# Gates by tanh and a VectorE instruction, placed one by one among other tiles, in an attention layer with a gate

### Which function is being tuned?

```python
xn = layernorm(x)
q, k, v = heads((xn @ wq.T + bq) * D ** -0.5), heads(xn @ wk.T + bk), heads(xn @ wv.T + bv)
attn = softmax(q @ k.T + causal_mask)                  # in float32, then float16
s = merge(attn @ v) @ wo.T + bo
pooled = xn.reshape(..., 1024 // 64, 64).sum(axis=-2)
g = silu(xn @ weight.T + pooled @ disha)               # silu(z) = z * sigmoid(z)
out = x + s * g
```

### What does the change do?

Silu is computed as z/2 * (1 + tanh(z/2)): the gates' weight is halved when it is put together, ScalarE writes tanh of the tile to SBUF, and VectorE adds one and multiplies by the tile. The table set of tanh also holds the exponential; the set with the logarithm is loaded again only where the layer norm needs it. Gates are now fillers like the others and are counted in QUOTA, with eight tiles in stage 1 and twelve each in stages 2 and 3. The output's weight lies in two halves by columns: the first has a place of its own and is loaded at the start of stage 2, the second still takes the gates' weight's place behind the last gate. VectorE's inversion of the row sums comes in four pieces in the order (NRA, NRB, NRC, NRM), where it was three.

```diff
@@ fillers
+    def gates(a, b):
+        return [("G", tt, h) for tt in range(a, b) for h in range(2)]
     if tc == 3:
-        return (K[2] + K[3] + v1[:2] + K[4] + K[5] + K[6] + K[7] + v1[2:] +
-                [("O", tt, h) for tt in range(12) for h in range(2)])
+        return (K[2] + K[3] + v1[:2] + K[4] + K[5] + v1[2:] + K[6] + K[7] + gates(*GATED[3]) +
+                [("O", tt, h) for h in range(2) for tt in range(2)] +
+                [("O", tt, h) for tt in range(2, 12) for h in range(2)])
...
+    if tc:
+        a, b = GATED[tc]
+        for i, g in enumerate(gates(a, b)):
+            q[5 + 3 * i // (2 * (b - a))].append(g)
     return sum(q, [])
-QUOTA = [[24] * NPAIR, [24] * NPAIR, [28] * NPAIR, [52, 52, 26, 37, 37, 37, 36, 35]]
+QUOTA = [[24] * NPAIR, [32] * NPAIR, [40] * NPAIR, [48] * NPAIR]
+GATED = {1: (0, 4), 2: (4, 10), 3: (10, 16)}
-GATES = {(1, 5): (0, 1, 2), (1, 7): (3, 4, 5), (2, 2): (6, 7, 8), (2, 7): (9, 10, 11), (3, 1): (12, 13, 14, 15)}
@@ schedule: fill, tensor
-        if tiles[n][0] != "G":
-            given[0] += 1
+        given[0] += 1
...
+            if w == ("G", NTT - 1, 1):
+                order.append(("WO", 1))
...
+            if tc == 2 and p == 0 and us[0][1] == 0:
+                order.append(("WO", 0))
...
-        if can and given[0] < target[0] + AHEAD:
+        if can and (given[0] < target[0] + AHEAD or s_next[0] == len(bs)):
             fill()
@@ schedule: vector
-            for us, piece in ((0.78, "NRA"), (1.75, "NRB")) * (k // 8 in TURNED) + ((0.75, "NRM"),):
+            for us, piece in ((0.78, "NRA"), (0.98, "NRB"), (0.78, "NRC")) * (k // 8 in TURNED) + ((0.75, "NRM"),):
@@ build_program
-    wo = at("wo_sb", [NP, ECH, E], F16, o_weff)
+    wo0 = at("wo0", [NP, ECH, 512], F16)
+    wo1 = at("wo1", [NP, ECH, 512], F16, o_weff)
...
+    th = at("th", [NP, 512], F32)
@@ vector_program
+                        dve.tensor_scalar(D2[:], D2[:], 0.5, None, ALU.mult).then_inc(s_d2h, 1)
+                        dve.wait_ge(s_d2h, 1)
-                    dve.tensor_add(Weff[:, ec, c], wbuf[h][:], D2[:, c]).then_inc(s_weff, 1)
+                    dve.scalar_tensor_tensor(Weff[:, ec, c], wbuf[h][:], 0.5, D2[:, c], ALU.mult,
+                                             ALU.add).then_inc(s_weff, 1)
...
+                elif t[0] == "EV" and t[2] == "G":
+                    _, n, _, tt, h = t
+                    dve.wait_ge(s_th, nth[n] + 1)
+                    g = XG[:, tt, 4 * h:4 * h + 4, :].rearrange("p a b -> p (a b)")
+                    dve.scalar_tensor_tensor(g, th[:], 1.0, ps(n), ALU.add, ALU.mult).then_inc(s_ev["G"], 1)
@@ scalar_program
-                elif t[0] == "SILU":
-                    act.preload_act_table(AF.Silu)
-                elif t[0] == "EXP":
+                elif t[0] == "TANH":
+                    act.preload_act_table_set(TANH_SET)
+                elif t[0] == "LN":
                     act.preload_act_table_set(EXP_SET)
-                elif t[0] == "EV" and t[2] == "G":
-                    _, n, _, tt, h = t
+                elif t[0] == "TH":
+                    n = t[1]
                     act.wait_ge(s_tile, made(n))
-                    g = XG[:, tt, 4 * h:4 * h + 4, :].rearrange("p a b -> p (a b)")
-                    act.activation(g, ps(n), AF.Silu).then_inc(s_ev["G"], 1)
+                    if nth[n] >= 1:
+                        act.wait_ge(s_ev["G"], nth[n])
+                    act.activation(th[:], ps(n), AF.Tanh).then_inc(s_th, 1)
```

More of the change, by code:

```diff
@@ L19 @@
 EXP_SET = "natural_log_exp_and_others"
+TANH_SET = "exp_and_others"
 def batches():
@@ L110, in schedule @@
     cur, given, target = [None, 0], [0], [48.0]
-    burst, silu = [], [None]
+    table = ["LN"]
     banked = []
     left = {}
-    gates_left = []
     residuals = [(tt, h) for tt in range(12, 16) for h in range(2)]
@@ L120, in o_index @@
     def o_index(tt, h):
-        return 2 * tt + h
+        return 2 * tt + h if tt > 1 else 2 * h + tt
     mode = ["whole"]
@@ L137, in fill_ready @@
             return False
-        src = burst if burst and burst[0] == "now" else None
-        if src:
-            return len(src) > 1 and there(("WEFF", 15), 0.3)
         while queue and queue[0][0] in ("LN", "WEFF"):
@@ L149, in fill_ready @@
                   there(("T", w[1]), 0.2) and there(("WV", w[2])) if w[0] == "V" else
+                  there(("WEFF", 15), 0.3) if w[0] == "G" else
                   there(("T", 4 * w[1] + 3), 0.2) and there(("WQK", 8 * w[1] + w[2])) if w[0] in "KQ" else
-                  there(("NRM", w[1] // 4 * 8 + 7), 0.3) and there(("WO",)))
+                  there(("NRM", w[1] // 4 * 8 + 7), 0.3) and there(("WO", w[2])))
             if j == 0 and not ok and not s_next[0] and w[0] == "T" and done.get(("LNA", w[1]), NEVER) < clock[0] + 0.9:
@@ L154, in fill_ready @@
             if ok:
-                if j and w[0] != "O":
+                if j and w[0] not in "OG":
                     queue.insert(0, queue.pop(j))
@@ L173, in fill @@
         if cur[0] is None:
-            now_burst = burst and burst[0] == "now"
-            w = burst.pop(1) if now_burst else queue.pop(0)
+            w = queue.pop(0)
             cur[0], cur[1] = len(tiles), 0
@@ L191, in fill @@
                 done["WQK", 8 * w[1] + w[2] + 3] = clock[0] + 4.5
[L192 to L195, removed]
+            if w == ("G", NTT - 1, 1):
+                order.append(("WO", 1))
+                done["WO", 1] = clock[0] + 7.0
     def tensor():
[L198 to L204, removed]
         b = s_next[0]
@@ L225, in tensor @@
             target[0] += QUOTA[tc][p] * act[us[0][1] // 2] / sum(act)
+            if tc == 2 and p == 0 and us[0][1] == 0:
+                order.append(("WO", 0))
+                done["WO", 0] = clock[0] + 7.0
             if tc == 3 and p == 0 and us[0][1] == 0:
@@ L247, in tensor @@
                     done["sums", 8 * tc + p] = free["PE"]
-                    if (tc, p) in GATES:
-                        burst[:] = ["soon", 1 + (cur[0] is not None), GATES[tc, p]]
-                        gates_left[:] = [("G", tt, h) for tt in GATES[tc, p] for h in range(2)]
                 return
-        if can and given[0] < target[0] + AHEAD:
+        if can and (given[0] < target[0] + AHEAD or s_next[0] == len(bs)):
             fill()
     def scalar():
[L256 to L267, removed]
+        if evictions and tiles[evictions[0]][0] == "G" and ("TH", evictions[0]) not in done and there(("tile", evictions[0]), 0.2):
+            if table[0] != "TANH":
+                table[0] = "TANH"
+                take("ACT", 1.35, ("table",), "TANH")
+                return
+            n = evictions[0]
+            take("ACT", 0.62, ("TH", n), "TH", n)
             return
@@ L279, in scalar @@
             if there(("LNS", tt), 0.1) and ("LNR", tt) not in done:
+                if table[0] != "LN":
+                    table[0] = "LN"
+                    take("ACT", 1.35, ("table",), "LN")
+                    return
                 take("ACT", 0.6, ("LNR", tt), "LNR", tt)
@@ L286, in scalar @@
             return
-        if burst and gates_left and all(("LNK", k) in done or k // 8 in TURNED for k in sums) and e_next[0] == 2 * s_next[0]:
-            take("ACT", 1.35, ("silu",), "SILU")
-            silu[0] = "on"
     def vector():
-        if evictions and tiles[evictions[0]][0] != "G" and there(("tile", evictions[0]), 0.27):
+        if evictions and there(("tile", evictions[0]), 0.27):
             n = evictions[0]
             w = tiles[n]
-            ok = w[0] != "T" or w[1] >= 4
+            ok = w[0] != "T" and (w[0] != "G" or there(("TH", n), 0.15))
             if w[0] == "O":
@@ L402, in schedule @@
         clock[0] += 0.02
-        assert clock[0] < 2000, (s_next, v_next, e_next, queue[:3], cur, evictions, sums, burst, silu)
+        assert clock[0] < 2000, (s_next, v_next, e_next, queue[:3], cur, evictions, sums)
     last = [len(tiles) + i for i in range(8)]
@@ L413, in schedule @@
         order.append(("MM", n, 0, ECH - 1))
-    order += [("NRA", 31), ("NRB", 31), ("NRM", 31)]
+    order += [("NRA", 31), ("NRB", 31), ("NRC", 31), ("NRM", 31)]
     for n in last[:4]:
@@ L430, in build_program @@
     wv_d = nc.dram_tensor("wv", [2, NP, ECH, 512], F16, kind="ExternalInput").ap()
-    wo_d = nc.dram_tensor("wo", [NP, ECH, E], F16, kind="ExternalInput").ap()
+    wo_d = nc.dram_tensor("wo", [2, NP, ECH, 512], F16, kind="ExternalInput").ap()
     wT_d = nc.dram_tensor("wT", [E, E], F32, kind="ExternalInput").ap()
@@ L547, in build_program @@
         s_wv = [sem(f"s_wv{i}") for i in range(2)]
-        s_wo = sem("s_wo")
+        s_wo = [sem(f"s_wo{i}") for i in range(2)]
         s_wqk = [sem(f"s_wqk{i}") for i in range(3)]
@@ L557, in build_program @@
         s_dt = [sem(f"s_dt{i}") for i in range(2)]
-        s_tile, s_turned = sem("s_tile"), sem("s_turned")
```

(18 more changed lines are left out.)

### Where does the old version spend its time?

The page is one execution under the profiler, slowest core; times in us unless marked ns, Lnnn a source line. Parts: engine busy times, 40 slices in busy tenths (PEclk is TensorE's granted clock), DMA queues, the critical chain, the costliest instruction groups (busy, mean ns, idle before and its releaser), DMA issues.

```text
span 523.6 us, 19885 instructions; the slowest of 8 cores (519.8 to 523.6 us)
## 1 busy us (share of the span) xinstructions
PE 491.9 (94%) x7806; PEld 228.1 (44%) x7806; DVE 243.2 (46%) x435; ACT 349.6 (67%) x415; POOL 116.8 (22%) x157
## 2 busy tenths in 40 slices
PE   4999999999999899999899998999997899999995
PEld 3444444444454454445344434444553334443453
DVE  5465565686432604442043333123401766865655
ACT  3355567687647658882788885687649788887830
POOL 0034332323302102220011221020201422461226
PEclk9999999999999899999899999999999999999999
DMA  8995375297111120620101141011313123233214
GB/s 229 265 195 139 91 203 147 64 174 168 61 43 43 41 43 6 140 63 3 42 3 41 43 122 43 8 38 42 80 49 139 68 77 101 95 112 103 85 60 163
DMA packets 30057, 47.49 MB, mean 91 GB/s; under 512 B 14992, under 2 KB 14992, under 8 KB 29584
## 3 DMA queue, kind: packets, MB, share of 16 engines
q1 hardware_dynamic: 29968, 46.22, 32.2%
HBM read 34.67 MB, written 8.39 MB: 82 GB/s over the span
## 4 chain that ended last, share of the span: by engine, by line
PE 84%; issue 5%; ACT 5%; DVE 4%; DMA 1%; POOL 0%; SPq 0%; DVEq 0%; ACTq 0%; POOLq 0%
PE PSF L735 49%; PE PSS L747 15%; PE PSO L767 13%; PE PSO L780 5%; ACT PT L943 4%; DMA xfirst<-x 1%; DVE tS L884 1%; PE PSO L775 1%; PE PSS L735 1%; PE PSS L692 0%; DVE xS L891 0%; DVE xS L893 0%; DVE xS L890 0%; DVE rS L895 0%; DVE KT L837 0%
## 5 line engine op out<-in xcount | busy, mean ns | idle before, releaser
L943 ACT ACTIVATE PT<-PSS,neg 128x1024 f16<-128x1024 f32 (+1 forms) x320 | 297.9, 983 | 89.0 <-PE PSS L747 88.4
L970 POOL TENSOR_TENSOR PT<-PT,tri_sb 128x256 f16<-128x256 f16 x128 | 89.5, 710 | 387.9 <-ACT PT L943 384.6
L735 PE MATMUL PSF<-XG,wqk 128*32 128x512 f16 x2048 | 131.0, 382 | 0.4 <-issue 0.4
L747 PE MATMUL PSS<-QA,KT 64*128 64x512 f16 (+3 forms) x640 | 100.5, 352 | 11.2 <-ACT PT L943 9.8
L767 PE MATMUL PSO<-PT,Vp 128*32 128x512 f16 (+3 forms) x1280 | 91.5, 355 | 2.0 <-POOL PT L970 0.7
L735 PEld LDWEIGHTS PSF<-XG,wqk 128*32 128x32 f16 x2048 | 55.6, 97 | 49.1 <-issue 10.9
L747 PEld LDWEIGHTS PSS<-QA,KT 64*128 64x128 f16 x640 | 30.8, 93 | 99.8 <-issue 95.8
L735 PE MATMUL PSF<-wv_sb,XG 128*32 128x512 f16 x1024 | 68.7, 385 | 0.9 <-issue 0.8
L735 PE MATMUL PSF<-wo_sb,QA 128*32 128x512 f16 x896 | 57.8, 380 | 2.6 <-DVE esb L857 1.8
L735 PE MATMUL PSF<-Weff,XG 128*32 128x512 f16 x1024 | 56.7, 379 | 2.2 <-DVE KT L837 1.4
L827 DVE TENSOR_TENSOR Vp<-PSF,bvb 128x512 f16<-128x512 f32 x32 | 21.9, 684 | 74.9 <-PE PSF L735 74.9
(11 more groups left out here) (53 smaller groups left out, 247.2 us busy)
## 6 DMA issues: line engine op xcount, KB each, us to landing
wqk<-wqk SPq DMA_DIRECT2D x32, 512.0 KB, 3.5
xin<-x SPq DMA_DIRECT2D x24, 256.0 KB, 3.8
out<-esb SPq DMA_DIRECT2D x24, 256.0 KB, 3.0
wbuf<-wT SPq DMA_DIRECT2D x16, 256.0 KB, 3.9
wv_sb<-wv SPq DMA_DIRECT2D x2, 1024.0 KB, 10.7
wo_sb<-wo SPq DMA_DIRECT2D x1, 2048.0 KB, 9.6
out<-elast SPq DMA_DIRECT2D x8, 256.0 KB, 2.9
xlast<-x SPq DMA_DIRECT2D x4, 256.0 KB, 4.2
```

Of the source, the lines that this page charges most:

```text
L735: ins = pe.matmul(ps(n)[c:c + 32, :], l[:, c:c + 32], r, start=ec == 0, stop=ec == ECH - 1)
L747: ins = pe.matmul(PSS[:, 2 * i + h, off:512], KT[64 * h:64 * h + 64, p, sc * NP:(sc + 1) * NP], QA[tc][64 * h:64 * h + 64, p, off:512], st ...
L943: act.activation(PT[u % 8][:, :, off:512], PSS[:, 2 * t[2]:2 * t[2] + 2, off:512], AF.Exp, bias=neg2[:], scale=0.125).then_inc(s_exp, 1)
L970: pool.tensor_tensor(a, a, tri2, ALU.mult).then_inc(s_mask, 1)
```

### How fast was the old version?

| | |
|---|---|
| median of 3 runs | 526.33 us (525.61 to 526.87) |
| the profiled execution, its own time | 525.15 us |
| its span, slowest core (others) | 523.6 us (519.8 to 523.5) |
| TensorE busy | 491.9 us, 94% |
| ScalarE busy | 349.6 us, 67% |
| VectorE busy | 243.2 us, 46% |
| GpSimd busy | 116.8 us, 22% |
| TensorE's share of the chain that ended last | 84% |

### What was predicted before the run?

The prediction took TensorE, busy 94% of the span, to bound the kernel. Its terms summed as 526.3 - 8 - 3 - 1 + 2 = 516 us, with a range of 506 to 527 us and faster at 0.80.

### Did it help?

Faster: a run takes 3.3% less time than it did.

The changed kernel takes 508.02 us (506.68 to 508.58, four runs) against 525.97 us before; the ratio is 0.9667 with a 95% interval of 0.9646 to 0.9687. By the ratio the change makes the kernel 17.5 us faster. Some executions show a lower granted clock on part of the cores and take longer; the times and ratios here leave those out.

The account below looks back on a forecast made before the run.

Parts of the forecast that it names:

- Waits of scores for exponentials: Scores waiting for the exponential holding their PSUM banks, put behind the last burst of gates: 8 of 9.8 us gone.
- Idle time hidden inside recorded matmuls: Third stage: true TensorE idle nearer 0.9 us a batch than the recorded 0.5 to 0.6; 3 us counted as gone.
- Nothing for fewer table loads: ScalarE sheds most of ten 1.28 us table loads; nothing counted, since TensorE mostly had fillers during them.
- Output tiles and the weight: All output tiles help fill the third stage; three VectorE passes of 0.7 to 0.8 us each press into its last part.
- New bank waits: Gate banks freed by two engines in turn, and output tiles crowding late in the third stage: 2 us charged.
- 1 us at the bursts' entries: At the bursts' entries the first gate tile waits for VectorE's last eviction; 1 us counted as gained.
- The other side: Queued tanh and crowded VectorE stall TensorE 0.5 us on 32 gate and 24 output tiles: 542 us, half 530; slower 0.14.

### Why was the prediction right in direction and short in size?

The main cause of the 17.5 us is that the gates no longer come in five bursts but in even portions among the other fillers, so that TensorE has independent tiles to work on while ScalarE computes exponentials. It acts in two places, seen in the time that a stretch takes on TensorE beyond its matmul work (its columns at 2.4 GHz), in the 23 pairs of heads of stages 1 to 3 ahead of the last. The five pairs that held a burst lost 22.5 us before and 10.1 after: in a burst scores stopped, and behind it TensorE waited for exponentials that had to start afresh. The other 18 pairs, which on the whole had fewer fillers before, lost 48.2 us before and 39.7 after. With the arithmetic, weight and order of the change in place, but lumpy quotas per pair, the kernel took 522.6 us instead of 508.0: the five pairs then lost 11.4, nearly as little as in the change, but the other 18 lost 50.8, and scores waited 9.4 us for exponentials instead of 1.9. The gate's cheaper arithmetic is what allows this, and by itself gains little: with bursts kept and tanh in place of silu the kernel took 525.45 us.

- *Waits of scores for exponentials, 9.8 us, of which I counted 8 as gone.* Right in size: 1.9 us are left. But I put them behind the last burst. Only 3.2 us of them lie in the first seven pairs of stage 3; stage 2 has 4.1 and stage 1 has 2.3.
- *Idle time hidden inside recorded matmuls, 3 us.* This is the step that failed, by size: recorded busy time fell by 11.1 us for the same 7806 matmuls, some 1.6 of it by the clock (estimated in the last section). I looked for it in one stretch of stage 3 (the third stage, as I called it) alone, behind the last burst. By time beyond matmul work, stage 2 gave 10.2 us, more than stage 3 (7.8 us). In stage 2 the pair with the third burst lost 6.7 us before and the last pair, with 13 chunks of filler, 4.5 us, where the changed kernel loses 1.6 to 2.7 us in every pair of that stage.
- *Nothing for fewer table loads.* Nearly right while the gates come in bursts (five loads fewer and 0.7 us), wrong as a reading of the path once gates are spread: seven loads put back among the spread gates cost 10.1 us, and still 6.8 us with an order that knew of them. ScalarE's slack of a third is an average; a load lands between two exponentials, and the scores behind them wait, 1.79 us at one of them. Gates by silu, with its own table, spread in the same way would pay for such loads; that was not run.
- *Output tiles and the weight.* I counted output tiles as fillers of stage 3 and as a burden on VectorE, but gave the weight's early load no price. Having half of the weight early is worth 5.4 us: with both halves loaded late, the kernel took 513.8 us, since stage 3 ran out of fillers, fell back to ScalarE's pace and then waited 2.47 us for an inverse of the row sums.
- *The inverse of the row sums in four pieces on VectorE.* I gave the finer cut no price; in three pieces, as before, the kernel took 510.9 us, 2.5 us more.
- *New bank waits, 2 us, less 1 us at the bursts' entries.* The sum came out about right, by luck: TensorE's recorded waits for VectorE, apart from one for the first layer norm, went from 4.7 us to 6.1 us. But waits for the fillers' two banks fell, from 3.8 to 3.3 us (2.0 us at bursts' entries gone, 0.8 us at one gate and 0.7 us at output tiles new). What grew is waits for the attention's result, behind VectorE's inverse, from 0.9 to 2.8 us, which I had not priced. The other side, half a microsecond of stall on every gate and output tile, did not occur.

The parts overlap: lumpy quotas (14.0), the late weight (5.4) and the coarser inverse (2.5) sum to more than 17.5 us. A late weight is in part itself a lack of fillers, and my lumpy quotas left two pairs leaner than the kernel before had. The split into 12.4 us at the bursts and 8.5 us in the other pairs is read from one profiled execution of each kernel; the loss of the five pairs in the kernel before lies between 20 and 23 us on all eight cores. Of the 12.4, some 2.6 us is TensorE's lower clock before (5.2 us of those pairs at half speed; see the last section), and the early weight has a share in the last of the five pairs (6.2 us before, 2.4 after), which was not isolated.

### What carries over to other kernels?

Where one engine must stay fed while another sets the pace of a chain, deal the independent work out evenly along the chain; a lump of it was paid for twice here, as a pause of the other engine (12.4 us) and as a famine elsewhere (8.5 us). Each piece that is spread has to be cheap on the chain's engine, so look first for what lets it share state, as tanh shares the exponential's table: seven table loads among the spread pieces cost 10.1 us. A slack in busy share says little in a statically ordered kernel: price an added instruction by what waits behind it.

### What did the hardware show beyond that?

TensorE's granted clock fell where TensorE had waited for ScalarE. The kernel before, in stretches of its slowest core behind the third burst (us, busy time and instructions of each engine, granted clock, DMA):

```profile
250.00:253.00 3.00, 1.06 (x16) 0.26 (x7) 0.00 (x0) 2.99 (x4) 0.00 (x0) 1.00 0.00 0
253.00:256.00 3.00, 3.00 (x30) 1.07 (x28) 0.00 (x0) 1.70 (x2) 0.00 (x0) 0.53 0.00 0
```

TensorE was busy 1.06 of 3 us while scores waited for ScalarE, and then ran near 0.5 of full speed, the lower of its levels of 1.2 and 2.4 GHz, for 3.4 us; it did the same at 174.7 us, in the lean pair of heads ahead of the second burst, after three such waits. Two cores of the same execution kept the full clock at the third burst, and lost 5.1 us in that pair of heads instead of 6.7. In the changed kernel's profiled execution no core fell between 17 and 500 us. The mean clock of the slowest core was 0.993 before and 0.996 after; 0.7% of 523.6 us is 3.7 us, 0.4% of 505.1 us is 2.0 us, so I estimate that some 1.6 us of the gain are clock.

VectorE's smallest instructions can stretch beside GpSimd's. In the changed kernel's stage 3, VectorE and then GpSimd:

```profile
413.76 0.17 DVE L901 COPY xS<-tS 64x16 f32<-64x16 f32 x1
413.94 1.13 DVE L902 COPY xS<-tS 64x16 f32<-64x16 f32 x1
415.18 1.02 DVE L904 TENSOR_TENSOR xS<-xS,tS 128x16 f32<-128x16 f32 x1
```

```profile
413.90 1.15 POOL L999 TENSOR_TENSOR elast<-elast,xlast 128x512 f32<-128x512 f32 x1
415.01 1.16 POOL L997 TENSOR_TENSOR elast<-bob,XG 128x512 f32<-128x512 f16 x1
```

A copy whose median is 0.17 us took 1.13 us, as long as the GpSimd instruction that had started 0.04 us earlier, and VectorE's next one was stretched likewise; both are on the way to the inverse that a later product with the values needs. With the output's weight loaded late, two such copies took 0.87 and 1.11 us just ahead of the wait of 2.47 us for the inverse. The Trainium skill (SBUF — State Buffer, "Who interferes with whom") says that the two engines share a pair of ports, and that an instruction of either that takes the pair holds it to its end while the other blocks; these rows agree, with 1.13 us beside 1.15. What it costs the kernel was not measured.
